# A graph attention layer: W loaded first and turned by transposes, small work moved into the first tiles

## The diff under test

- W's eight loads are issued first, from two queues (three by ScalarE, five by SP behind the loads of dst); the loads of x move from ScalarE's queue to SP's, behind W.
- W's blocks are turned by two transposes with the identity; the attention columns come from two narrow matmuls with `attn_mix`, which needs the attention vectors, made by VectorE behind the first step of the order test. x's first two tiles are turned after all of W.
- The order test's matmul moves behind W's fourth block; its branch on VectorE moves behind the first two tiles of x.
- The counts' matmuls become bfloat16 and move into tile 0; the records are made in tiles 0 to 3. Their store goes behind table store 3, and the rows' store from tile 3 to tile 6.
- The last scores are stored ahead of the last table store; GpSimd waits for them to be made, not to be stored.

```diff
@@ -132,10 +132,11 @@
 
 
         build = ExitStack()
-        ones = sb("ones", [P, P], c=build)
+        ones = sb("ones", [LANES, 1], c=build)
+        ones_b = sb("ones_b", [LANES, P], BF16, build)
         attn_col = sb("attn_col", [P, 2, 2], c=build)
         head4 = sb("head4", [P, 4], c=build)
-        IB = sb("IB", [P, 2, WC], c=build)
+        attn_mix = sb("attn_mix", [P, 2, WC - P], c=build)
         Wnat = sb("Wnat", [P, 2 * R, F], c=build)
         WT = [sb(f"WT{l}", [P, KT, 2 * R, WC], F32R, build) for l in "hl"]
         sdr = sb("sdr", [P, 2, RH], c=build)
@@ -155,10 +156,11 @@
         unsorted = sb("unsorted", [1, 1], I32, build)
         wlast = sb("wlast", [LANES, 2], I32, build)
         glast = sb("glast", [LANES, 2], c=build)
-        cmp = sb("cmp", [LANES, 2, STEPS], c=build)
+        cmp = sb("cmp", [LANES, 2, STEPS], BF16, build)
         gcol = sb("gcol", [HALF, 2], I32, build)
         recS = sb("recS", [HALF, 2, REC], c=build)
         ends = sb("ends", [HALF, 2, 2, H], c=build)
+        xT = sb("xT", [P, 3, 2, KT, P], F32R, build)
 
         sort = ExitStack()
         own = sb("own", [OP, OG * OT], I32, sort)
@@ -284,17 +285,22 @@
                 sp.dma_start(a[SPRAY:FULL, :], lanes(e)[SPRAY:FULL, :]).then_inc(done, 16)
                 sp.dma_start(a[FULL:LANES, 0:REST], e[FULL * 2 * GE:E].rearrange("(g e) -> g e", g=1)).then_inc(done, 16)
 
-            sp.wait_ge(pads, 4)
+            sp.wait_ge(pads, 2)
             load_edges(dstE, dst, dst_in)
             sp.dma_start(nxt[0:SPRAY, :], lanes(dst)[1:SPRAY + 1, 0:2]).then_inc(dst_in, 16)
             sp.dma_start(nxt[SPRAY:FULL, :], dst[FULL * 2 * GE:FULL * 2 * GE + 2].rearrange("(g e) -> g e", g=1)).then_inc(dst_in, 16)
-            for r in range(R):
+            for r in (1, 3, 5, 6, 7):
                 sp.dma_start(Wnat[:, 2 * r:2 * r + 2, :], W[r].rearrange("(a o) f -> o a f", a=2)).then_inc(w_in[r], 16)
+            for c in range(6):
+                sp.dma_start(xres[:, 4 * c:4 * c + 4, :], x[4 * c * P:4 * (c + 1) * P, :].rearrange("(j p) f -> p j f", p=P)).then_inc(x_in[c], 16)
+            sp.wait_ge(pads, 5)
+            sp.dma_start(xres[0:TAIL, WINDOWS - 1, :], x[(WINDOWS - 1) * P:N, :]).then_inc(x_in[6], 16)
             load_edges(srcE, src, edges_in)
             load_edges(typE, etype, edges_in)
 
-            sp.wait_ge(rec_made, 11)
-            sp.dma_start(rec_d.rearrange("(q j) c -> q (j c)", j=2), recE[:, :, :].rearrange("q j c -> q (j c)")).then_inc(rec_out, 16)
+            def store_records():
+                sp.wait_ge(rec_made, 11)
+                sp.dma_start(rec_d.rearrange("(q j) c -> q (j c)", j=2), recE[:, :, :].rearrange("q j c -> q (j c)")).then_inc(rec_out, 16)
 
             def store_table(n):
                 sp.wait_ge(h_out, 4 * n + 4)
@@ -336,8 +342,12 @@
                     sp.dma_start(sdw[:, k, a, :], sdst_d[ds(w, 1), :, :].rearrange("a p c -> p (a c)")).then_inc(sdw_in[k], 16)
 
             for n in range(WINDOWS):
+                if n == WINDOWS - 1:
+                    store_scores(n - 4)
                 store_table(n)
                 if n == 3:
+                    store_records()
+                if n == 6:
                     store_rows()
                 if n == 9:
                     sp.wait_ge(rows_out, 6 * 16)
@@ -345,7 +355,7 @@
                         load_dst(b)
                         load_types(b)
                         load_masks(b)
-                if n % 5 == 4:
+                if n % 5 == 4 and n < WINDOWS - 1:
                     store_scores(n - 4)
             sp.wait_ge(tabs, 1)
             sp.wait_ge(sdst_st, 5 * 16)
@@ -381,6 +391,7 @@
             nc.gpsimd.iota(iota_col[:, :], pattern=[[1, 1]], base=0, channel_multiplier=1).then_inc(consts, 1)
             nc.gpsimd.iota(giota[:, :], pattern=[[1, 2]], base=0, channel_multiplier=2).then_inc(consts, 1)
             nc.gpsimd.memset(ones[:, :], 1.0).then_inc(consts, 1)
+            nc.gpsimd.memset(ones_b[:, :], 1.0).then_inc(consts, 1)
             pool.wait_ge(consts0, 2)
             nc.gpsimd.affine_select(out=ident[:, :], in_=ident[:, :], compare_op=ALU.not_equal, fill=1.0,
                                     base=0, pattern=[[-1, P]], channel_multiplier=1).then_inc(consts, 1)
@@ -446,7 +457,7 @@
             pool.wait_ge(idx_made, 2)
             pool.wait_ge(ltab_made, 2)
             pool.wait_ge(rows_out, 6 * 16)
-            pool.wait_ge(sdst_st, 5 * 16)
+            pool.wait_ge(sd_low, WINDOWS)
             for s_, n in stored(WINDOWS):
                 pool.wait_ge(s_, n)
 
@@ -488,9 +499,10 @@
         def _(pe):
             HI_LO = ((0, 0), (0, 1), (1, 0))
 
-            pe.wait_ge(consts, 6)
-            pe.wait_ge(flag_steps, 3)
-            nc.tensor.matmul(psE[0][0:1, 256:258], ones[0:LANES, 0:1], bad[:, :], start=True, stop=True).then_inc(bad_mm, 1)
+            def test_order():
+
+                pe.wait_ge(flag_steps, 3)
+                nc.tensor.matmul(psE[0][0:1, 256:258], ones[:, :], bad[:, :], start=True, stop=True).then_inc(bad_mm, 1)
 
             def turn_W(c):
 
@@ -498,7 +510,11 @@
                 if c >= 4:
                     pe.wait_ge(wt_lo, c - 3)
                 for k in range(KT):
-                    mm = nc.tensor.matmul(psH[c % 4][:, k * WC:(k + 1) * WC], Wnat[:, c, k * P:(k + 1) * P], IB[:, c % 2, :], start=True, stop=True)
+                    nc.tensor.transpose(psH[c % 4][:, k * WC:k * WC + P], Wnat[:, c, k * P:(k + 1) * P], ident[:, :])
+                if c == 0:
+                    pe.wait_ge(mix_made, 2)
+                for k in range(KT):
+                    mm = nc.tensor.matmul(psH[c % 4][:, k * WC + P:(k + 1) * WC], Wnat[:, c, k * P:(k + 1) * P], attn_mix[:, c % 2, :], start=True, stop=True)
                 mm.then_inc(wt_mm, 1)
 
             def turn_x(n):
@@ -532,23 +548,26 @@
                                               start=k + m == 0, stop=k == KT - 1 and m == 2)
                 mm.then_inc(h_mm, 1)
 
-            pe.wait_ge(ib_made, 4)
+            pe.wait_ge(consts, 7)
             for c in range(2 * R):
                 turn_W(c)
-                if c == 8:
-                    turn_x(0)
-                if c == 12:
-                    turn_x(1)
-            pe.wait_ge(cmp_made, 2)
-            pe.wait_ge(xt_lo, 2)
-            for j in range(2):
-                nc.tensor.matmul(psX[0][:, 256:256 + STEPS], ones[0:LANES, :], cmp[:, j, :], start=j == 0, stop=j == 1).then_inc(cnt_mm, 1)
-            for h_ in range(2):
-                for j in range(2):
-                    nc.tensor.matmul(psX[1][0:HALF, 256 + h_:257 + h_], cmp[:, j, h_ * HALF:(h_ + 1) * HALF], ones[0:LANES, 0:1],
-                                     start=j == 0, stop=j == 1).then_inc(cnt_mm, 1)
+                if c == 3:
+                    test_order()
+            turn_x(0)
+            turn_x(1)
             pe.wait_ge(wt_lo, 2 * R)
             score(0)
+
+            def count_steps():
+
+                pe.wait_ge(cmp_made, 2)
+                pe.wait_ge(xt_lo, 3)
+                for j in range(2):
+                    nc.tensor.matmul(psX[0][:, 256:256 + STEPS], ones_b[:, :], cmp[:, j, :], start=j == 0, stop=j == 1).then_inc(cnt_mm, 1)
+                for h_ in range(2):
+                    for j in range(2):
+                        nc.tensor.matmul(psX[1][0:HALF, 256 + h_:257 + h_], cmp[:, j, h_ * HALF:(h_ + 1) * HALF], ones_b[:, 0:1],
+                                         start=j == 0, stop=j == 1).then_inc(cnt_mm, 1)
 
             def turn_index(n, t):
 
@@ -582,8 +601,8 @@
 
             for n in range(WINDOWS):
                 chunk(n, 0)
-                if n < 2:
-                    pe.wait_ge((cnt_made, gcol_made)[n], 1)
+                if n in (1, 2):
+                    pe.wait_ge((gcol_made, cnt_made)[n - 1], 1)
                 if n - 1 in INDEX_AT:
                     pe.wait_ge(idx_made, n - INDEX_AT[0])
                 if n - 1 == INDEX_AT[1]:
@@ -598,6 +617,8 @@
                 chunk(n, 2)
                 if n + 1 < WINDOWS:
                     score(n + 1)
+                if n == 0:
+                    count_steps()
                 chunk(n, 3)
                 if n in INDEX_AT:
                     turn_index(n, n - INDEX_AT[0])
@@ -698,12 +719,14 @@
 
         @block.scalar
         def _(act):
+            def load_W(r):
+                act.dma_start(Wnat[:, 2 * r:2 * r + 2, :], W[r].rearrange("(a o) f -> o a f", a=2)).then_inc(w_in[r], 16)
+
+            load_W(0)
             for a, v in enumerate((attn_src, attn_dst)):
                 act.dma_start(attn_col[:, a, :], v.rearrange("h d -> (h d)").rearrange("(a o) -> o a", a=2), allow_slow_non_contiguous=True).then_inc(attn_in, 16)
-            for c in range(6):
-                act.dma_start(xres[:, 4 * c:4 * c + 4, :], x[4 * c * P:4 * (c + 1) * P, :].rearrange("(j p) f -> p j f", p=P)).then_inc(x_in[c], 16)
-            act.wait_ge(pads, 5)
```

(83 more changed lines are left out.)

## The computation

```python
def reference(x, src, dst, edge_type_8, W, attn_src, attn_dst):
    h_all = jnp.einsum('nf,rof->rno', x, W).reshape(r, n, h, d)
    h_src = h_all[edge_type, src]
    h_dst = h_all[edge_type, dst]
    scores = jnp.einsum('ehd,hd->eh', h_src, attn_src) + jnp.einsum('ehd,hd->eh', h_dst, attn_dst)
    scores = jnp.where(scores > 0, scores, 0.2 * scores)
    amax = jnp.maximum(jax.ops.segment_max(scores, dst, num_segments=n), 0.0)
    w = jnp.exp(scores - amax[dst])
    denom = jax.ops.segment_sum(w, dst, num_segments=n) + 1e-12
    msg = h_src * (w / denom[dst])[..., None]
    out = jax.ops.segment_sum(msg, dst, num_segments=n)
    return layernorm(x + out.reshape(n, h * d))
```

## The kernel as it stood

| what | value |
|---|---|
| median of three runs (lowest, highest) | 769.53 us (765.12, 769.54) |
| the profiled execution's own time, its span | 768.63 us, 767.0 us |
| busy: PE, VectorE, ScalarE, GpSimd | 605.3, 503.7, 346.8, 409.1 us |
| tile loop, from first score matmul to last matmul | 24.9 to 189.5 us, 6.5 us a tile |
| PE busy from 60 to 120 us | 60.0 of 60 us |
| PE busy from 0 to 25 us | 13.0 of 25 us |
| PE busy from 190 to 210 us | 5.1 of 20 us |
| a table store of 1088 KB, issue to landing | 4.1 us |

### Its profile

The page is one execution under the profiler, slowest core; times in us unless marked ns, Lnnn a source line. Parts: engine busy times, 40 slices in busy tenths (PEclk is TensorE's granted clock), DMA queues, the critical chain, the costliest instruction groups (busy, mean ns, idle before and its releaser), DMA issues.

```text
span 767.0 us, 13108 instructions
## 1 busy us (share of the span) xinstructions
PE 605.3 (79%) x2918; PEld 420.4 (55%) x2918; DVE 503.7 (66%) x1447; ACT 346.8 (45%) x1148; POOL 409.1 (53%) x425
## 2 busy tenths in 40 slices
PE   4999999998347978788987887877788978787640
PEld 4788888887124545455654555554455655455430
DVE  4532311110256887888787888787878888888887
ACT  2444444444304454456454456454455444456302
POOL 0100000000577777777777777777777777773343
PEclk9999999999557998999889999999989899999785
DMA  9555394444576676676666676667676666751004
GB/s 280 164 200 211 153 300 181 168 180 180 131 185 172 166 189 190 184 191 183 162 186 186 183 195 176 166 186 191 176 201 155 183 188 187 182 148 27 0 0 167
DMA packets 76871, 131.42 MB, mean 171 GB/s; under 512 B 44163, under 2 KB 52904, under 8 KB 73571
## 3 DMA queue, kind: packets, MB, share of 16 engines
q1 hardware_dynamic: 53860, 71.87, 28.9%
q0 software_dynamic: 19168, 55.52, 28.5%
q10 hardware_dynamic: 3766, 3.20, 1.3%
HBM read 97.44 MB, written 33.11 MB: 170 GB/s over the span
## 4 chain that ended last, share of the span: by engine, by line
PE 57%; DVE 26%; issue 7%; DVEq 4%; POOL 2%; DMA 2%; ACT 1%; SPq 0%; ACTq 0%; POOLq 0%
PE psH L666 19%; PE psH L531 19%; PE psX L618 6%; PE psE L628 5%; DVE M L1167 5%; DVE ohT L1085 3%; POOL G L464 2%; PE psE L521 2%; DVE msd L1095 2%; DVE ml L1109 2%; DVE fwd L1104 2%; DVE accW L1186 2%; PE psE L634 2%; DVE mx L1152 2%; DMA Wnat<-in_W 1%
## 5 line engine op out<-in xcount | busy, mean ns | idle before, releaser
L464 POOL DMA_INDIRECT G<-table,idx x392 | 377.6, 963 | 283.2 <-DMA sdst_d<-sdo 164.0
L666 PE MATMUL psH<-M,onehot 128*128 128x264 f32 x880 | 269.6, 435 | 53.5 <-DVE M L1167 48.5
L666 PEld LDWEIGHTS psH<-M,onehot 128*128 128x128 f32 x880 | 171.7, 210 | 109.1 <-issue 44.8
L752 ACT ACTIVATE apart<-iota_f,negslot 128x128 f32<-128x128 f32 x440 | 151.8, 392 | 10.1 <-DMA sdst_d<-sdo 5.6
L1167 DVE TENSOR_TENSOR M<-G,psH 128x528 f32<-128x528 f32 x220 | 152.8, 695 | 0.7 <-PE psH L657 0.7
L531 PE MATMUL psH<-WTh,xT 128*128 128x512 f32 x400 | 137.3, 405 | 0.0
L1186 DVE TENSOR_TENSOR accW<-psH,accW 128x264 f32 x220 | 94.8, 431 | 55.1 <-PE psH L666 33.2
L618 PE MATMUL psX<-ohT,sdw 128*64 128x256 bf16 x660 | 82.1, 311 | 40.7 <-DVE ohT L1085 25.2
L726 ACT COPY hbuf<-psH 128x512 f32<-128x512 f32 x100 | 58.8, 588 | 88.7 <-PE psH L531 88.7
L618 PEld LDWEIGHTS psX<-ohT,sdw 128*64 128x64 bf16 x660 | 40.1, 118 | 91.6 <-issue 55.1
L760 ACT ACTIVATE onehot<-apart 128x256 f32<-128x256 f32 x220 | 88.2, 401 | 3.2 <-PE psH L666 3.0
(11 more groups left out here) (161 smaller groups left out, 453.9 us busy)
## 6 DMA issues: line engine op xcount, KB each, us to landing
table<-hbuf SPq DMA_DIRECT2D x24, 1088.0 KB, 4.1
drow<-dst_d SPq DMA_DIRECT2D x22, 640.0 KB, 6.3
sdw<-sdst_d SPq DMA_DIRECT2D x220, 48.0 KB
typ<-typ_d SPq DMA_DIRECT2D x44, 160.0 KB, 6.3
G<-table,idx POOLq DMA_INDIRECT x392
msk<-mask_d SPq DMA_DIRECT2D x22, 160.0 KB
xres<-in_x ACTq DMA_DIRECT2D x6, 512.0 KB, 10.0
out<-xres SPq DMA_DIRECT2D x4, 640.0 KB
```

What stands on the lines that cost most here:

```text
L464: nc.gpsimd.indirect_dma_start(G[:, g % RING, t, :], None, table, bass.IndirectOffsetOnAxis(ap=idx[:, g, t:t + 1], axis=0)).then_inc(gath[ ...
L666: mm = nc.tensor.matmul(psP[s % 2][:, 0:ROW], onehot[:, s % HOTS, t, :], M[:, s % MSGS, t, :], start=t == 0, stop=t == T - 1)
L752: a_ = nc.scalar.activation(apart[:, s % 2, t, :], iota_f[:, :], ACT.Abs, bias=negslot[:, s, t:t + 1])
```

## On the chip

New time over old: 1.0039, so close to no change.

| | before | after |
|---|---|---|
| median (lowest, highest), 20 runs each | 767.90 us (765.0, 770.26) | 770.82 us (767.82, 773.95) |
| ratio, 95% interval | | 1.0039 (1.0027 to 1.0052) |
| profiled execution: time, span | 768.63, 767.0 us | 773.95, 772.2 us |
| first score matmul | 24.93 us | 26.89 us |
| last copy of the tile loop starts | 189.48 us | 193.28 us |

The kernel became slower by 0.4%, where 0.9% faster was forecast (762.7 from 769.5 us). The profiled execution after is its slowest, 3.1 us above the median. Up to the first gather it is 2.56 us behind the kernel before, near the 2.9 us between the medians. The further 2.6 us between the two spans lie behind the first gather; that stage took 567.5 to 573.3 us in the eight traces of this case, so they are not read as an effect of the change.

The account below looks back on a forecast made before the run. Two stretches set the end: W's loads and turn before the tile loop, and the last scores' store before the gathers. 769.5 - 4.7 (5.2 earlier, counts cost about 0.5) - 2.0 = 762.8, say 762.7 us; range 757.5 to 767.5.

Parts of the forecast that it names:

- A time within 1% of before: Whole kernel: outcome within 1% of the time before, chance 0.55, against 0.41 faster and 0.04 slower; 1% bound at 761.8 us.
- W is no longer waited for: Kernel start: 2.1 MB of W loads ahead of 3.2 MB of x; attention columns ready near 7.7 us.
- the order test hold back W's first turn: Kernel before: VectorE starts the test's first turn at 8.10 us; W's first matmul starts at 10.89.
- The pace of the turn: W's turn: four blocks of about 0.8 us, twelve of 0.6, ending near 18.2; first score 5.2 us earlier.
- The strongest way to slower: First four tiles: moved work holds VectorE, TensorE waits 1 to 3 us each; with slower gathers 773 us; slower's chance 0.04.
- A lower clock among the later gathers: Tail: later gathers meet a lower clock, named with the VectorE waits for 773 us; slower's chance 0.04.
- The last scores stored early: Before the gathers: only the table's tail is waited for, 2.5 to 3 us to landing; gain 2 us.

## Afterwards

### Why the prediction was wrong

The prediction was 762.7 us, 757.5 to 767.5, from 769.5 us before; the kernel went from 767.90 to 770.82 us, ratio 1.0039 (1.0027 to 1.0052). A time within 1% of before had the largest chance, 0.55, but as a gain that falls a little short. That the time moved so little is luck: a loss of 3.8 us up to the end of the tile loop, where a gain was forecast, met a gain of 1.24 us behind it.

**The main cause.** With W turned by two transposes and two matmuls of 8 columns, TensorE stays at its lower clock, 1.2 GHz, through the whole turn of 16 blocks and into tile 0, the first of the 25 tiles. A block takes 1.17 us, so the turn goes from 6.5 to 25.2 us and eats all that the earlier W loads gave. The same block took 1.17 us where a trace records a granted clock of 0.50, and 0.62 us at 1.00. With this one part undone and the rest of the change kept, the kernel took 758.48 us, 12.3 us less than the kernel after and 0.9857 of the kernel before (0.9809 to 0.9906). With this part alone added to the kernel before it took 777.85 us, 9.5 us more.

**W is no longer waited for: right.** The first block was forecast to wait for the attention columns until near 7.7 us; they were there at 6.5 us, as the small dst loads landed at 5.6 us instead of 8.1. No block behind the first waited for W. One reading behind this step was wrong: the prediction had the order test hold back W's first turn in the kernel before, but by the trace TensorE was done with the test's matmul at 9.92 us and waited 0.97 us more, for W's own load. Both were moved forward, so the sum didn't suffer.

**The pace of the turn: the step that failed.** The sum took 0.6 us a block for twelve blocks from the trace before, where the passes had 136 columns, and 0.8 us for four, 10.4 us in all. It took for granted that six shorter passes would hardly alter this, and so that TensorE's clock would rise as before. The measured turn took 18.7 us. For the wide passes the sum is good: put back, they turned the 16 blocks in 10.2 us. A block of the six passes can take 0.62 us too, 9.9 us for 16 by estimate: it did so where TensorE had been brought to 2.4 GHz by wide matmuls before the turn. But there the granted clock fell back to 0.50 after 4.5 us of the turn, and the block took 1.17 us again. So the number of passes was judged rightly and the clock was not. Instead of coming 5.2 us sooner, the first score matmul, with which the tile loop starts, came 1.96 us later (26.89 against 24.93 us).

**Tile 0: a cost that the prediction didn't have.** The low clock outlasts the turn until about 33.0 us, and a pass of 512 columns takes 0.43 us there instead of 0.23. From the first score to the last copy of the tile loop the kernel after needs 166.4 us, and 163.6 us with the wide turn put back: 2.8 us. The strongest way to slower that the prediction named, VectorE held by the moved work in the first tiles, was not it: with the wide turn, all that work stays where the change put it, and the tile loop is 1.0 us shorter than before (163.6 against 164.55 us). A lower clock among the later gathers was named with it. From the first gather to the end the granted clock was 0.85 in the traced execution after and 0.87 before; that execution is the slowest of 20, and the medians leave only 0.4 us for this stage.

**The last scores stored early: right in kind, too large.** 2 us were forecast; from the last copy to the first gather it went from 6.88 to 5.64 us, 1.24 us. The table's tail needs 3.63 us from its issue to landing, where 2.5 to 3 were taken for its small size.

**The sum, with measured terms.** +1.96 (first score) + 1.84 (tile loop, 166.39 against 164.55) - 1.24 (stores) = +2.56 us at the first gather; the medians differ by 2.92 us. With the wide turn put back, the first gather comes at 187.41 us, 8.95 us before that of the kernel before, and the medians differ by 9.9 us. Apart from the turn the change was thus worth more than the 6.7 us forecast for all of it.

**Which part of the turn does it.** Plain matmuls instead of the transposes did not help: 778.92 us, a block at 1.70 us to the end. The narrow matmuls widened from 8 to 128 columns of mostly zeros did: the clock rose after about 4.3 us of the turn, and the kernel took 761.96 us, ratio 0.9903 (0.9869 to 0.9938). The transposes were the same in it. So the short passes, not the transposes, keep the clock down here, with one reservation: the widened passes also moved ahead of the transposes in a block, and that order was not tried apart. Short passes do not keep it down in every mix: with all six passes kept and four of 128 columns added to each block, the clock rose in the traced execution, after 12.8 us of the turn.

The Trainium skill, "TensorE: Matmul & The Clock Gate", section "What's actually happening", says that "the default state is throttled, and activity releases the throttle". The traces agree in part: every kernel here begins at the slow pace, and with the wide turn put back, from 6.55 us on, the fast pace comes some 5 us later. But the turn by short passes kept TensorE busy without a gap for 18.7 us and did not release it. The same page, in the section "Part 4: PE-mode transpose", says that the full clock doesn't engage for transposes. The runs here decide otherwise for this case: with no transpose of W left the clock stayed low, and with all of them kept beside wide matmuls it rose at about 11 us.

### What to carry to other kernels

Fewer columns are not less time where they change TensorE's clock: before taking a pace from a trace for new passes, ask whether the passes in front of and among them are of the kind that ran at that pace, and write a second sum at about twice the duration (here 1.17 us a block instead of 0.62). A stage that opens a kernel with short passes behind full weight loads deserves it most, as it may carry the low clock into the stage behind. Compare the start-to-start time of one and the same pass at two places, as here 0.43 and 0.23 us: it shows the clock even where the clock column does not.

### What the runs showed of the hardware

- The granted clock reads 1.00 at the start of every trace here, at the slow pace as well (blocks of 1.17 us from 6.5 to 25.2 us in the kernel after). Where the clock had risen first and then fell, the column reads 0.50 at the same 1.17 us. The clock records in each trace begin at the first rise, and the column counts the time ahead of them as 1.00: at 33.0 us in the kernel after, 14.7 us before, 11.4 us with the wide turn put back, 39.5 us with plain matmuls for the transposes. So ahead of that point its 1.00 shows nothing.
- A busy TensorE can lose its clock: with no idle time between 10.7 and 25.8 us it went from 1.00 to 0.50 at about 15.2 us, within the turn by transposes and 8-column matmuls.
- With two more matmuls of 128 columns (four passes) in each block, four executions of one program took 769.4, 769.7, 781.6 and 784.5 us. In the traced one, 769.7 us, the clock rose at about 19 us, after more than 12 us of the turn.
- More work can be faster: 120 columns of zeros added to each attention matmul saved 8.9 us of 770.8.
